# First layer's attention: the pairs of query tiles of a batch in the order first, second, fourth, third

## The diff under test

In `UNITS` the pairs of a batch change places. Before, the pairs came as 0, 3, 1, 2, which is tiles 0, 1, 6, 7, 2, 3, 4, 5. After, they come as 0, 1, 3, 2, which is tiles 0, 1, 2, 3, 6, 7, 4, 5. The slots that make queries keep their places, after the fourth and after the twelfth unit. So tiles 2 and 3 now stand ahead of a query slot, and tiles 6 and 7 between it and tiles 4 and 5. Each unit's own work is the same, and so is the number of instructions.

```diff
-    UNITS = [(b, t) for b in range(B) for m in (0, 3, 1, 2) for t in (2 * m, 2 * m + 1)]
+    UNITS = [(b, t) for b in range(B) for m in (0, 1, 3, 2) for t in (2 * m, 2 * m + 1)]
     SLOTS = [("unit", i) for i in range(4)] + [("query", 1)] + [("unit", i) for i in range(4, 12)] + [("query", 0)] + [("unit", i) for i in range(12, 16)]
```

## The program it belongs to

```python
q = jnp.einsum('bsh,he->bse', x, w_q).reshape(b, sq, GROUPS, HPG, KVC)
...
scores = jnp.einsum('bqgpd,bkgd->bgqpk', q, k) * (SCALE / LAYER_INDEX)
...
causal = jnp.arange(sq)[:, None] >= jnp.arange(sk)[None, :]
scores = jnp.where(causal[None, None, :, None, :], scores, -jnp.inf)
probs = jax.nn.softmax(scores, axis=-1).astype(x.dtype)
ctx = jnp.einsum('bgqpk,bkgd->bqgpd', probs, v).reshape(b, sq, HEADS * KVC)
return jnp.einsum('bse,eh->bsh', ctx, w_dense)
```

## Baseline

| | |
|---|---|
| Time, median of 3 | 3695.55 us (3692.95 to 3698.3) |
| The profiled execution's own time | 3696.46 us |
| Its span | 3694.6 us |
| Granted TensorE clock, mean | 0.963 |
| TensorE busy in the span (PE) | 3383.6 us, 92% |
| VectorE (DVE) | 2425.9 us, 66% |
| ScalarE (ACT) | 1566.6 us, 42% |
| Stretch of the heads of layer 0, 76 to 906 us: PE busy | 793.14 of 830 us |
| The same: DVE, ACT busy | 518.71 and 447.76 us |
| The same: granted clock | 0.97 in the first 104 us, then 1.00 |

### Profiler output for the unedited kernel

How to read it: one execution, slowest core, us unless ns; L and a number is a source line. 1 busy time by engine, 2 the same in 40 slices (tenths; PEclk the granted TensorE clock), 3 DMA queues, 4 the chain that set the end, 5 groups by cost and what they waited for, 6 DMA issues and landing times. The chain is left out here.

```text
span 3694.6 us, 65160 instructions
## 1 busy us (share of the span) xinstructions
PE 3383.6 (92%) x21360; PEld 2611.6 (71%) x21360; DVE 2425.9 (66%) x4492; ACT 1566.6 (42%) x2872; POOL 1181.3 (32%) x854
## 2 busy tenths in 40 slices
PE   8999999999988999999985779999779998799997
PEld 6888888887666888888862445555368886488883
DVE  4666666666335656665655878887478887488873
ACT  4555555554324444444432236666233333333332
POOL 4011020200236666666643200000114444444444
PEclk9999999999999999999998879999879999899998
DMA  5000000010001000000000412221144442244431
GB/s 175 4 13 16 1 26 3 26 36 1 0 0 56 20 13 18 17 19 17 19 0 23 183 60 82 82 81 62 37 125 109 118 116 71 57 113 111 111 97 49
DMA packets 134113, 199.98 MB, mean 54 GB/s; under 512 B 23120, under 2 KB 78288, under 8 KB 133968
## 3 DMA queue, kind: packets, MB, share of 16 engines
q1 hardware_dynamic: 127888, 190.55, 16.7%
q0 software_dynamic: 6144, 8.39, 1.4%
HBM read 162.06 MB, written 36.57 MB: 54 GB/s over the span
## 5 line engine op out<-in xcount | busy, mean ns | idle before, releaser
L2137 DVE TENSOR_REDUCE l2h_half<-l2h_s 128x1 f32<-128x512 f32 x512 | 337.2, 685 | 47.9 <-PE l2h_s L2039 45.2
L791 DVE TENSOR_REDUCE l0h_negtop<-l0h_sc 128x1 f32<-128x128 f32 (+7 forms) x256 | 193.1, 754 | 190.0 <-PE l0h_sc L687 186.3
L2124 ACT ACTIVATE l2h_PT<-l2h_s 128x1024 f32<-128x1024 f32 x256 | 248.3, 1022 | 163.6 <-PE l2h_s L2049 163.5
L813 DVE TENSOR_TENSOR l0h_PTL<-l0h_tp,l0h_PTH 128x512 fp32r<-128x512 f32 (+3 forms) x384 | 200.7, 551 | 124.4 <-ACT l0h_PTH L869 121.6
L869 ACT ACTIVATE l0h_PTH<-l0h_tp 128x512 fp32r<-128x512 f32 (+3 forms) x384 | 175.4, 496 | 221.2 <-PE l0h_tp L698 221.1
L2039 PE MATMUL l2h_s<-l2h_K,l2h_Q 128*128 128x512 f32 x512 | 219.1, 466 | 22.8 <-DMA l2h_K<-l_split 20.0
L879 ACT ACTIVATE l0h_probs<-l0h_sc,l0h_negtop 128x128 f32<-128x128 f32 (+7 forms) x256 | 190.2, 743 | 116.6 <-DVE l0h_negtop L791 115.6
L159 POOL TENSOR_TENSOR XN<-XN,n_rstd 128x512 f32<-128x512 f32 x24 | 29.9, 1266 | 566.5 <-DVE n_rstd L140 566.5
L765 POOL TENSOR_TENSOR l0a_wq_lo<-l0a_wq,l0a_wq_hi 128x256 fp32r<-128x256 f32 x15 | 11.1, 737 | 611.3 <-ACT l0a_wq_hi L853 611.3
L713 PE MATMUL l0h_cx<-l0h_PTH,l0a_VH 128*128 128x256 f32 (+1 forms) x640 | 183.5, 287 | 17.0 <-DVE l0h_PTL L813 17.0
L698 PE MATMUL l0h_tp<-ident,l0h_probs 128*128 128x128 f32 x1152 | 177.7, 277 | 20.8 <-DVE l0h_PTL L813 20.8
(11 more groups left out here) (449 smaller groups left out, 9918.7 us busy)
## 6 DMA issues: line engine op xcount, KB each, us to landing
l3p_decb<-l_decays SPq DMA_DIRECT2D x128, 256.0 KB, 4.3
l3p_w<-L_w SPq DMA_DIRECT2D x34, 512.0 KB, 3.7
l2h_Q<-l_split SPq DMA_DIRECT2D x64, 256.0 KB
l2h_K<-l_split SPq DMA_DIRECT2D x64, 256.0 KB
l3p_prow<-l_decays SPq DMA_DIRECT2D x128, 128.0 KB, 3.1
l_split<-l2q_hi SPq DMA_DIRECT2D x16, 512.0 KB, 3.6
l_split<-l2q_lo SPq DMA_DIRECT2D x16, 512.0 KB, 3.8
l3p_wgu<-L_ffn_w_gate_up SPq DMA_DIRECT2D x32, 256.0 KB, 4.8
```

The lines of the kernel that those rows point to most:

```text
L791: dve.reduce_max(negtop[:, i % 4:i % 4 + 1], sc[s % 2][:, 0:(t + 1) * P], AX_X, negate=True).then_inc(top_ready, 1)
L813: dve.tensor_tensor(PTL[part], tp[n % 2][:, 0:m * P].rearrange("p (m n) -> p m n", m=m), PTH[part].bitcast(F32), ALU.subtract).then_inc(pt ...
L2124: act.activation(PT[:, b, kb, :], s2[kb % 2][:, :], ACT.Exp, scale=L2_SCALE).then_inc(exped, 1)
L2137: dve.reduce_max(half[:, b, t, z:z + 1], bank(slot_of(i))[:, :], AX_X).then_inc(s1_read, 1)
```

## Timing with the edit

The kernel needs nearly the same time, 0.45% less.

The kernel takes 3677.1 us in the median of 9 runs (3668.94 to 3689.74), against 3695.25 us before on the same chip (9 runs, 3689.38 to 3698.3). The ratio is 0.9955, with a 95% interval of 0.9945 to 0.9965. That is 18.2 us faster, outside the stated range. The profiled execution took 3672.85 us, with a span of 3671.1 us.

What follows compares the result with a forecast made beforehand. TensorE was taken to bound layer 0's heads, busy 793.14 of 830 us. Waits of 1.13 to 1.38 us per batch against 1.13 us gave 0 to 8 us more, taken as 4.5 us: 3700 us, range 3688 to 3713.

Steps and rivals of the forecast that it cites:

- the wait behind the query slot: Heads of layer 0, old order: tile 7's values wait about 0.5 us after the query slot; claimed to go.
- the one at tile 4: Old order: 0.61 us when tile 4's second half needs the PSUM tile of tile 3; claimed to change form.
- the new waits: All TensorE waits of a batch in the new order: 1.13 to 1.38 us, against 1.13 us before.
- The wait ahead of tile 4's turning: New order: tile 4's first half needs tile 7's first PSUM tile; 0.65 us, or 0.9 us with the row maximum delayed.
- The wait inside that turning: New order, tile 4's turning: its second half waits some 0.15 us more.
- The wait ahead of tile 5's values: New order: tile 5's values follow tile 2's short scores instead of tile 6's; a new wait of 0.33 us.
- the old waits: TensorE's waits for PTL in the old order: 19.7 + 16.4 = 36.1 us, 1.13 us in each of 32 batches.

## Looking back

### Why the prediction was wrong

The forecast was 3700 us with a range of 3688 to 3713 us, and the kernel takes 3677.1 us, 18.2 us less than before. Some words first: a query slot is the slot in which queries are made ahead, a round is the stretch from one query slot to the next, and PTL is the remainder that VectorE writes for the turned probabilities of a tile. TensorE needs a tile's PTL before it weighs the values, and the PSUM tile is free again only after it.

**The main cause.** In the old order the query slot stood right behind tiles 6 and 7, between them and their values. VectorE's low part of the queries (1.28 us for the pair of operations) stood ahead of tile 7's PTL, and TensorE waited 0.70 us for it in each round. The new order puts tiles 2 and 3 ahead of the query slot. The same work of VectorE now stands ahead of tile 3's PTL, which is short, and TensorE has tile 7's long scores to make before it needs it. VectorE, then TensorE, of the kernel after:

```profile
417.01 1.29 DVE L797 SCALAR_TENSOR_TENSOR l0a_QL<-l0h_sc,l0a_QH 128x512 fp32r<-128x512 f32 x2
418.21 1.08 DVE L791 TENSOR_REDUCE l0h_negtop<-l0h_sc 128x1 f32<-128x896 f32 x1
...
419.28 0.67 DVE L813 TENSOR_TENSOR l0h_PTL<-l0h_tp,l0h_PTH 128x512 fp32r<-128x512 f32 x1
```

```profile
420.51 0.36 PE L713 MATMUL l0h_cx<-l0h_PTH,l0a_VH 128*128 128x256 f32 x1
```

PTL ends at 419.95 us and the values start at 420.51 us, so 0.56 us are to spare and the wait goes. This gain, less what longer waits elsewhere take of it, makes each round 0.51 us shorter, and 32 rounds 16.3 of the 18.2 us. It is shown from two sides. With VectorE's query work cut, the old order's round fell from 26.11 to 25.44 us (25.47 us when cut from the second head on) and the wait vanished, while the new order's round stayed at 25.60 us. With the new order in one batch of two, the wait was gone in every second round, and two rounds took 51.70 us, against 52.22 us with the old order in both and 51.20 us with the new one.

**What it gives back.** Two waits that followed each other on VectorE have become one. In the old order TensorE waited for tile 7's PTL, and later 0.92 us for tile 3's to free a PSUM tile, behind tile 5's row maximum. In the new order tile 7's PTL is the one behind that row maximum, and tile 4's turning waits for it: 0.81 us ahead of its first block and 0.27 us inside it. A short new wait of 0.20 us stands ahead of tile 5's values. This part is read from the timelines; no run changed the row maximum by itself.

**Right: which waits go, stay and come.** The prediction had the wait behind the query slot go, the one at tile 4 stay in another form, and a new one come ahead of tile 5's values. It put the new waits at 1.13 to 1.38 us for each round, and from start to start they are 0.81 + 0.27 + 0.20 = 1.28 us. That the sum fits is in part luck, as its terms miss in both directions:

- The wait ahead of tile 4's turning was put at 0.65 us, or 0.9 with a delay. Its own rows give 0.55 us: the row maximum begins 0.20 us after the start of the turning, PTL ends 1.76 us later, and TensorE is busy for 0.97 us with the turning and 0.44 us with the scores. It measured 0.81 us: the turning took 0.80 us and not 0.97, the row maximum began 0.18 us later (0.25 us had been allowed for), and PTL came 0.15 us sooner behind it.
- The wait inside that turning was put at 0.15 us and measured 0.27 us.
- The wait ahead of tile 5's values was put at 0.33 us and measured 0.20 us: PTL ends 1.63 us after the turning, close to the 1.7 foreseen, but TensorE arrives after 1.49 us and not 1.36.

**The step that failed: the size of the old waits.** The prediction took 1.13 us for each round from the list of waits (19.7 + 16.4 = 36.1 us over 32). From start to start the same waits are 0.70 + 0.92 = 1.62 us, and two more that no run explains, 0.07 us within tile 7's turning and 0.07 us at the dense product behind it, stand in no list at all, as the modelled ends of the records cover them: 1.76 us in all. The new waits had been built from starts, the old ones were taken from the idle column, and the difference of the two came out near zero, at 0 to +0.25 us, where one yardstick gives 1.28 - 1.76 = -0.48 us. The round itself moved by -0.51 us, 16.3 us over 32. With 1.76 us as its base the same sum would have said 12 to 20 us faster.

**A term left out: the first slots.** Another 1.9 us are gained outside the rounds, some 1.6 us of them ahead of the first query slot, with TensorE's granted clock at 0.50, the lower of its two levels (1.2 of 2.4 GHz). The windows of the kernel before and then of the one after (window, its us, busy us of PE, PEld, DVE, ACT and POOL, clock, DMA share, GB/s):

```profile
76.00:78.00 2.00, 2.00 (x9) 1.63 (x9) 0.72 (x2) 1.13 (x4) 2.00 (x1) 0.50 0.74 221
78.00:80.00 2.00, 2.00 (x9) 1.50 (x8) 0.00 (x0) 0.29 (x2) 1.37 (x2) 0.50 0.92 332
80.00:82.00 2.00, 2.00 (x6) 1.61 (x6) 1.29 (x2) 1.15 (x2) 1.86 (x2) 0.50 0.13 41
82.00:84.00 2.00, 2.00 (x11) 1.37 (x11) 1.31 (x3) 0.66 (x4) 2.00 (x2) 0.93 0.00 0
```

```profile
76.00:78.00 2.00, 1.45 (x7) 1.09 (x6) 0.42 (x1) 1.11 (x5) 2.00 (x1) 0.53 0.88 270
78.00:80.00 2.00, 2.00 (x10) 1.34 (x9) 1.11 (x3) 1.02 (x4) 1.12 (x2) 0.62 0.87 310
80.00:82.00 2.00, 2.00 (x10) 1.63 (x9) 0.79 (x3) 1.09 (x3) 1.86 (x2) 1.00 0.04 14
```

Early in the heads TensorE runs at the lower level, until about 82 us before and until between 78 and 80 us after. In the old order the long scores of tiles 6 and 7 fell into it (2.53 and 2.66 us, against 1.48 and 1.50 us later on), in the new one those of tiles 2 and 3 (1.25 and 1.55 us, against 0.78 and 0.82 us later on). So the lower level cost 2.2 us on the one pair and 1.2 us on the other, a difference of 1.0 us. No run changed this alone. With the old order at the start the first query slot began between 81.5 and 82.6 us in four executions, the kernel before being the latest, and with the new one between 79.4 and 79.7 us in three, so up to 1.2 us of the gain can be one execution's luck.

**The total.** 16.3 + 1.9 = 18.2 us is what separates the ends of the heads (915.1 and 896.9 us). That the medians differ by just as much is partly chance: the two profiled executions differ by 23.6 us, so 5.4 us of their difference lie behind the heads, where the change does nothing.

### What to carry to other kernels

Measure both sides of a change with one yardstick. On TensorE take the distance between starts, less the same distance where nothing holds it up: here the list of idle times showed 36.1 us of waits where the starts showed about 32 x 1.76 = 56 us. Compare only steps with the same kind of work behind them: eight blocks took 0.80 us ahead of scores and some 0.88 us ahead of a dense product, with no wait in either. When a software pipeline has one slot that loads a helper engine much more than the others, put short items ahead of it and long work of the busy engine behind it. Then see which wait takes the place of the old one: here 1.28 us of 1.76 us were left.

### What the runs showed of the hardware that was not expected

TensorE is held up without any idle time in its records when the wait is short: the dense product took 0.75 against 0.68 us, the turning of eight blocks ahead of it 0.95 us against some 0.88 us, and one start came 0.23 us after the last where 0.03 us is usual, all with nothing in the idle column. How soon the next start follows depends on its kind: 0.03 us after the last block of a turning where scores come next, 0.11 us where a dense product does. The Trainium skill, "TensorE: Matmul & The Clock Gate", under "Step-by-step: what each phase is for", has the drain of one matmul overlap the fill of the next. The traces agree: a mask matmul's record lasts 0.23 us, with its end modelled, and the next start follows 0.07 us after its own.

The same code behind the heads doesn't always take the same time. Layer 1, from its first key projection to its last, took 776.8 us before, 775.9 us after, and 774.8 to 788.2 us in the profiled executions of five variants with the same instructions behind the heads, at a mean granted clock of 0.960 to 0.964 for the whole kernel. Nine runs of the new order spread over 20.8 us, nine of the old over 8.9 us. A difference of 10 us in the total can therefore stand against one of 20 us in the heads, and for a local cause the local distance is the better evidence.
